# Keys projected first, the gate in a PSUM bank of its own, and the keys-values product behind the value product

## The chip, the core and the metric

The kernel runs on one core of a Trainium2 chip. The metric is the device time of one execution in microseconds. Before the change three runs took 1644.05, 1648.44 and 1649.09 us; the median is 1648.44.

## What is computed

Two blocks stand behind each other: linear attention with a decaying state, and a mixture of experts. The input has 8 sequences of 1024 rows of 128 numbers. Each of the two blocks is followed by a residual and a normalisation of the rows. The attention, cut to what matters, is:

```python
xn = layer_norm(x)                                   # (8, 1024, 128)
Q, K, V = xn @ WQ.T + bQ, xn @ WK.T + bK, xn @ WV.T + bV     # 16 heads of 64
gate = silu(xn @ Wg.T + bg)
alpha = sigmoid(alpha_logit)                         # one decay per head and key column
def step(h, qkv):                                    # over the rows in time
    q, k, v = qkv
    h = alpha[None, :, :, None] * h + k[:, :, :, None] * v[:, :, None, :]
    return h, einsum('bhi,bhij->bhj', q, h)
_, o = scan(step, zeros, (Q, K, V))
x = layernorm(x + x + (o * gate).reshape(...) @ WO.T + bO)
```

The second block adds a shared feed-forward layer and the two best of eight experts for each row, weighted by a softmax; then the rows are normalised again.

## The kernel before

The rows are cut into 16 groups of 512: four sequences times a chunk of 128 rows in time. The first eight groups are one half of the sequences, the last eight the other. The attention handles a group in eight passes, one for each pair of heads (`p` from 0 to 7). Pass number `n` is `8 g + p`. The recurrence is unrolled inside a chunk: scores of queries with keys, a mask, the product with the values, plus the contribution of the state that the chunk before left. Everything is float32. Each engine has its program written out by hand, and the engines meet through counting semaphores only; each engine executes its own instructions in the order written. There is no scheduler.

TensorE (PE) is software-pipelined by one pass. In pass `n` it does, in this order:

- `scores`: four transposes of the decayed keys `kd` into `ps_t` (L261, "the transposes"), then 32 small products of `kd` with the decayed queries `qd` into the two banks `ps_a` (L269, "the scores"). A wait for `qd_done` stands ahead of the transposes.
- the projections of the next pass: queries into `ps_qg` (L243), keys into `ps_kv` (L247), gate into `ps_qg` again (L249), values into `ps_kv` again (L252). The gate waits until ScalarE has read the queries out of `ps_qg` (`q_done`), the values wait until VectorE has read the keys out of `ps_kv` (`kd_done`).
- `outputs`: the state's part into `ps_o` (L279, "state times queries"), the product of keys and values that updates the state, into `ps_s` (L287, "keys times values"), and the masked scores times the values into `ps_o` (L294, "the value product").
- `project_o` (L304): the output projection of the pass before, into `ps_y`.

All eight PSUM banks are taken: `ps_qg`, `ps_kv`, two `ps_a`, `ps_t`, `ps_s`, `ps_o`, `ps_y`.

In a group's last pass (`p` = 7), called the turn here, the next rows have to be normalised and transposed first (L238, then ScalarE's copy `xnT`). There the order is: scores, transposes of the next rows, outputs, output projection of pass 6, then queries of the next group, output projection of pass 7, keys, gate, values. The next pass begins with its transposes.

VectorE (DVE) does, in pass `n`: the transposed keys with their decay (`kbar`, L607), the two masks (L772), the decayed keys of the next pass (`kd`, L601), the biased values (`v_sb`, L613), the state update (`next_state`, L783, two instructions), and the gated output (`gated`, `og`, L789). Between these it does the other work of some passes: in pass 0 the residual sum and its statistics, which end between passes 0 and 1; in pass 3 the statistics of the next rows (L584); in pass 4 the choice of experts, behind the state update and the gated output; in pass 5 gates and slots.

ScalarE (ACT) moves the queries (L419) and the gate with its Silu (L422) out of PSUM. GpSimd (POOL) makes `qd` from the queries in four multiplications (L486), which PE needs for the scores of the pass that follows; after them it scatters rows to memory in passes 5 to 7.

After the attention come a phase over the experts' tiles and a phase for the shared layer. They use the same PSUM banks under other names.

Of the kernel before, what the change touches and what calls it, by code (L numbers as in the profile page):

```python
# [17 lines left out]
ALU = mybir.AluOpType  # L18
ACT = mybir.ActivationFunctionType
AX = mybir.AxisListType  # L20

P = 128
DH = 64
HEADS = 16
NP = HEADS // 2
# [22 lines left out]
def attention_and_experts(nc, x, wq, wk, wv, wg, wo, bq, bk, bv, bg, bo, alpha_logit, gamma, beta,  # L48
# [11 lines left out]
    with ctx:  # L60
# [82 lines left out]
        ps_t, ps_s, ps_o, ps_y = (ps(n, [P, NB, P]) for n in ("ps_t", "ps_s", "ps_o", "ps_y"))  # L143
# [89 lines left out]
        def _(pe):  # L233
# [7 lines left out]
            def project_q(n, p):  # L241
                pe.wait_ge(gate_done, n)
                pe.matmul(ps_qg[:], wq_sb[:, p, :], flat(xnT), start=True, stop=True).then_inc(q_ready, 1)  # L243

            def project_kgv(n, p):
                pe.wait_ge(v_done, n)
                pe.matmul(flat(ps_kv), wk_sb[:, p, :], flat(xnT), start=True, stop=True).then_inc(k_ready, 1)  # L247
                pe.wait_ge(q_done, n + 1)
                pe.matmul(ps_qg[:], wg_sb[:, p, :], flat(xnT), start=True, stop=True).then_inc(g_ready, 1)  # L249
# [5 lines left out]
            def scores(n, u):  # L255

                pe.wait_ge(a_masked, 2 * n + 2)
                pe.wait_ge(qd_done, n + 1)
# [3 lines left out]
                last.then_inc(kT_ready, 1)  # L262

# [9 lines left out]
            def outputs(n, p, u, half):  # L273
# [8 lines left out]
                pe.wait_ge(kbar_done, n + 1)  # L282
                pe.wait_ge(v_done, n + 1)
                for b in range(NB):
                    for h in range(2):
                        own = slice(DH * h, DH * h + DH)
                        last = pe.matmul(ps_s[own, b, 0:DH], kbar[:, u, b, own], v_sb[:, u, b, own], start=True, stop=True,  # L287
                                         skip_group_check=True)
                last.then_inc(kv_ready, 1)

# [6 lines left out]
                last.then_inc(o_ready, 1)  # L297

# [13 lines left out]
            pe.wait_ge(xnT_done, 1)  # L312
            project_q(0, 0)
            pe.wait_ge(consts, ALL_CONSTS)
            project_kgv(0, 0)
# [25 lines left out]
            def group(half, g, first=False):  # L341
                for p in range(NP):
# [14 lines left out]
                    if p < NP - 1:  # L357
                        project_q(n + 1, p + 1)
                        project_kgv(n + 1, p + 1)
# [16 lines left out]
                    pe.wait_ge(xnT_done, g + 2)  # L376
                    project_q(n + 1, 0)
                    project_o(g, n, p, u)
                    project_kgv(n + 1, 0)
# [12 lines left out]
        def _(act):  # L392
# [22 lines left out]
            def projections(n, p, u):  # L415
# [6 lines left out]
                act.activation(flat(gate[:, u]), ps_qg[:], ACT.Silu, bias=bg_sb[:, p:p + 1]).then_inc(gate_done, 1)  # L422
# [814 lines left out]
```

## Time and profile before

| What | Value |
|---|---|
| median of three runs | 1648.44 us |
| the profiled execution | 1649.58 us |
| its span, first to last instruction | 1647.7 us |
| mean granted clock of TensorE | 0.978 |
| PE busy, 60 to 1240 us | 1141.16 of 1180.00 us |
| DVE busy, 60 to 1240 us | 752.03 us |
| POOL busy, 60 to 1240 us | 639.30 us |
| ACT busy, 60 to 1240 us | 257.85 us |

The profiled execution lies 1.14 us above the median of the runs and 1.9 us above its own span. The attention takes the stretch from the start to about 1207 us, the last scatters and tables follow, and from about 1252 us on the experts' tiles and the shared layer run. A group of the attention takes about 74 us: the transposes of the next rows start at 606.23 us in one group and at 680.19 us in the one after it.

In the rows further down, PE is TensorE's products and PEld its weight loads. A product of 128x512 or four of 128x128 is executed as several instructions, which a row joins as one with a count. Products overlap with the next weight load, and their ends are modelled; so starts are read, not ends. Where a product's row and its weight load start together, the product itself begins about 0.1 us later.

### The profile page before, as it was taken

To read this page: it belongs to the slowest core of one execution; us is meant where nothing else is said; L and a number is where in the kernel's file an instruction comes from. 1 tells how busy PE (TensorE), PEld (TensorE's weight loads), DVE (VectorE), ACT (ScalarE), POOL (GpSimd) and SP (SyncE) were. 2 spreads that over 40 slices of the span, in tenths; PEclk is the share of its full clock that TensorE was granted. 3 is DMA by queue.
4 is the path that set the end of the run, shared out by engine and by line. 5 is a ranking of instruction groups with operands and counts; after the bars stand their busy time and mean duration, and the time that the engine had idled before them with its cause. 6 is when DMAs were issued, how large, how long until landed. Compare 5 with 4: busy or idle time off the path is not lost. (4 is left out here: it accounts for less than half of the span.)

```text
span 1647.7 us, 46884 instructions
## 1 busy us (share of the span) xinstructions
PE 1533.7 (93%) x18603; PEld 1082.6 (66%) x18603; DVE 961.9 (58%) x2432; ACT 408.8 (25%) x903; POOL 866.9 (53%) x1051
## 2 busy tenths in 40 slices
PE   5999999999999999999999999999935999999896
PEld 3777677777777677777777777777732656565454
DVE  6656566666656566666656566666652333333487
ACT  1121212122221212121221222222212444444221
POOL 6445555555555554555555554655551445444465
PEclk9999999999999999999999999999966999999998
DMA  5000000000010000001000000001021222222354
GB/s 186 2 21 12 25 12 24 16 21 28 13 29 12 24 13 23 15 21 34 7 29 12 24 15 21 15 21 34 7 80 47 66 69 66 68 68 64 99 179 147
DMA packets 58036, 68.90 MB, mean 42 GB/s; under 512 B 10176, under 2 KB 42306, under 8 KB 57568
## 3 DMA queue, kind: packets, MB, share of 16 engines
q1 hardware_dynamic: 48480, 46.16, 9.1%
q0 software_dynamic: 8480, 17.13, 3.2%
q8 instruction: 153, 2.51, 0.6%
q10 hardware_dynamic: 864, 2.63, 0.5%
q14 instruction: 59, 0.48, 0.1%
HBM read 37.74 MB, written 28.66 MB: 40 GB/s over the span
## 5 line engine op out<-in xcount | busy, mean ns | idle before, releaser
L486 POOL TENSOR_TENSOR qd<-q_sb,q_decay 128x512 f32<-128x512 f32 (+3 forms) x516 | 430.3, 865 | 392.0 <-ACT q_sb L419 386.2
L419 ACT ACTIVATE q_sb<-ps_qg,bq_sb 128x512 f32<-128x512 f32 x129 | 88.6, 687 | 652.0 <-PE ps_qg L243 652.0
L1019 POOL DMA_INDIRECT y_dram<-ye,xs x136 | 133.6, 982 | 167.6 <-DVE ye L1008 157.8
L772 DVE TENSOR_TENSOR att<-ps_a,mask 128x512 int32<-128x512 int32 x256 | 164.5, 684 | 46.0 <-PE ps_a L269 46.0
L783 DVE SCALAR_TENSOR_TENSOR state<-state,pw,ps_s 64x256 f32<-64x256 f32 x256 | 122.6, 479 | 103.6 <-PE ps_s L287 101.5
L252 PEld LDWEIGHTS ps_kv<-wv_sb,xnT 128*128 128x128 f32 x1032 | 124.9, 191 | 88.0 <-DVE kd L601 88.0
L613 DVE TENSOR_TENSOR v_sb<-ps_kv,bv_sb 128x512 f32<-128x512 f32 x129 | 89.0, 690 | 142.5 <-PE ps_kv L252 142.5
L539 POOL DMA_INDIRECT xs_dram<-erows,slot x128 | 126.3, 987 | 68.6 <-issue 34.6
L252 PE MATMUL ps_kv<-wv_sb,xnT 128*128 128x128 f32 x1032 | 145.8, 284 | 1.1 <-DVE kd L601 1.0
L304 PE MATMUL ps_y<-wo_sb,og 128*128 128x128 f32 x1024 | 146.6, 286 | 0.0
L243 PE MATMUL ps_qg<-xnT,wq_sb 128*128 128x512 f32 x258 | 144.5, 642 | 1.0 <-issue 1.0
L249 PE MATMUL ps_qg<-xnT,wg_sb 128*128 128x512 f32 x258 | 143.4, 638 | 0.0
L304 PEld LDWEIGHTS ps_y<-wo_sb,og 128*128 128x128 f32 x1024 | 125.2, 191 | 26.8 <-issue 26.8
L601 DVE SCALAR_TENSOR_TENSOR kd<-ps_kv,bk_sb,k_decay 128x512 f32<-128x512 f32 x129 | 96.5, 748 | 76.9 <-PE ps_kv L247 76.3
L269 PE MATMUL ps_a<-qd,kd 64*32 64x128 f32 (+3 forms) x8192 | 140.3, 237 | 0.0
L279 PE MATMUL ps_o<-qd,state 128*128 128x128 f32 x1024 | 137.7, 277 | 0.0
L294 PE MATMUL ps_o<-att,v_sb 128*64 128x128 f32 x2048 | 133.9, 273 | 0.0
L247 PE MATMUL ps_kv<-xnT,wk_sb 128*128 128x512 f32 x258 | 132.5, 595 | 0.0
L269 PEld LDWEIGHTS ps_a<-qd,kd 64*32 64x32 f32 x8192 | 116.4, 105 | 23.2 <-issue 21.4
L422 ACT ACTIVATE gate<-ps_qg,bg_sb 128x512 f32<-128x512 f32 x129 | 88.7, 688 | 168.7 <-PE ps_qg L249 168.7
L279 PEld LDWEIGHTS ps_o<-qd,state 128*128 128x128 f32 x1024 | 124.6, 192 | 0.0
L607 DVE TENSOR_TENSOR kbar<-ps_t,kbar_decay 128x512 f32<-128x512 f32 x128 | 87.8, 686 | 48.0 <-PE ps_t L261 48.0
(177 smaller groups left out, 2174.7 us busy)
## 6 DMA issues: line engine op xcount, KB each, us to landing
xs<-xs_dram SPq DMA_DIRECT2D x144, 66.0 KB, 1.8
state<-y_dram SPq DMA_DIRECT2D x16, 512.0 KB, 3.8
x_in<-x SPq DMA_DIRECT2D x17, 256.0 KB, 3.4
x_res<-x SPq DMA_DIRECT2D x16, 256.0 KB, 3.4
x_dram<-erows SPq DMA_DIRECT2D x16, 256.0 KB, 2.8
kbar<-x_dram SPq DMA_DIRECT2D x16, 256.0 KB, 4.0
out<-v_sb SPq DMA_DIRECT2D x16, 256.0 KB, 2.2
xs_dram<-pad SPq DMA_DIRECT2D x39, 66.0 KB, 1.8
```

Source lines behind the costliest of these rows:

```text
L243: pe.matmul(ps_qg[:], wq_sb[:, p, :], flat(xnT), start=True, stop=True).then_inc(q_ready, 1)
L247: pe.matmul(flat(ps_kv), wk_sb[:, p, :], flat(xnT), start=True, stop=True).then_inc(k_ready, 1)
L249: pe.matmul(ps_qg[:], wg_sb[:, p, :], flat(xnT), start=True, stop=True).then_inc(g_ready, 1)
L252: last = pe.matmul(ps_kv[:, b, :], xnT[:, b, :], wv_sb[:, p, :], start=True, stop=True)
L269: last = pe.matmul(ps_a[h][keys, b, BL * a:P], kd[rows, u, b, keys], qd[a][rows, u, b, :], start=True, stop=True, skip_group_check=True)
L279: pe.matmul(ps_o[:, b, :], state[:, p, b, :], qd[0][:, u, b, :], start=(b == 0), stop=False, skip_group_check=True)
L294: last = pe.matmul(ps_o[DH * h:DH * h + DH, b, :], v_sb[:, u, b, DH * h:DH * h + DH], att[:, h, b, :], start=False, stop=(b == NB - 1), sk ...
L304: last = pe.matmul(ps_y[:, b, :], og[:, u, b, :], wo_sb[:, p, :], start=(p == 0 and b == 0), stop=(p == NP - 1 and b == NB - 1), skip_grou ...
L486: last = pool.tensor_tensor(qd[a][:, u], q_sb[:, u, :, BL * a:P], decay, ALU.mult)
L539: pool.indirect_dma_start(out=xs_dram, out_offset=bass.IndirectOffsetOnAxis(slot[:, b, k:k + 1].bitcast(U32), 0), in_=erows[:, b, k, :], i ...
L772: dve.tensor_tensor(att[:, h].bitcast(I32), ps_a[h][:].bitcast(I32), mask[:].unsqueeze(1).to_broadcast([P, NB, P]), ALU.bitwise_and)\
L1019: pool.indirect_dma_start(out=y_dram, out_offset=bass.IndirectOffsetOnAxis(xs[:, v, P:P + 1].bitcast(U32), 0), in_=ye[:, v, :], in_offset= ...
```

## The change

The gate gets the bank `ps_g`, which replaces `ps_s`. The keys-values product moves behind the value product and writes to the first 256 columns of `ps_kv`. The keys are projected ahead of the queries, and their product waits for the state update, since that now reads `ps_kv`. In `scores` the transposes stand ahead of the waits for masks and queries. At the turn the order becomes keys, output projection of pass 7, queries, gate, values. On DVE the gated output comes ahead of the state update. The diff, without the two lines that hand `ps_g` to the expert phase in place of `ps_s` and without three renamed calls:

```diff
-        ps_t, ps_s, ps_o, ps_y = (ps(n, [P, NB, P]) for n in ("ps_t", "ps_s", "ps_o", "ps_y"))
+        ps_t, ps_g, ps_o, ps_y = (ps(n, [P, NB, P]) for n in ("ps_t", "ps_g", "ps_o", "ps_y"))
+        kv_flat = ps_kv[:].rearrange("p b t -> p (b t)")
...
             def project_q(n, p):
+                pe.wait_ge(q_done, n)
+                pe.matmul(ps_qg[:], wq_sb[:, p, :], flat(xnT), start=True, stop=True).then_inc(q_ready, 1)
+
+            def project_k(n, p, states):
+                pe.wait_ge(v_done, n)
+                pe.wait_ge(state_done, states)
+                pe.matmul(flat(ps_kv), wk_sb[:, p, :], flat(xnT), start=True, stop=True).then_inc(k_ready, 1)
+
+            def project_gv(n, p):
                 pe.wait_ge(gate_done, n)
-                pe.matmul(ps_qg[:], wq_sb[:, p, :], flat(xnT), start=True, stop=True).then_inc(q_ready, 1)
-
-            def project_kgv(n, p):
-                pe.wait_ge(v_done, n)
-                pe.matmul(flat(ps_kv), wk_sb[:, p, :], flat(xnT), start=True, stop=True).then_inc(k_ready, 1)
-                pe.wait_ge(q_done, n + 1)
-                pe.matmul(ps_qg[:], wg_sb[:, p, :], flat(xnT), start=True, stop=True).then_inc(g_ready, 1)
+                pe.matmul(flat(ps_g), wg_sb[:, p, :], flat(xnT), start=True, stop=True).then_inc(g_ready, 1)
                 pe.wait_ge(kd_done, n + 1)
...
             def scores(n, u):
 
+                pe.wait_ge(kd_done, n + 1)
+                for b in range(NB):
+                    last = pe.transpose(ps_t[:, b, :], kd[:, u, b, :], ident[:])
+                last.then_inc(kT_ready, 1)
                 pe.wait_ge(a_masked, 2 * n + 2)
                 pe.wait_ge(qd_done, n + 1)
-                pe.wait_ge(kd_done, n + 1)
-                for b in range(NB):
-                    last = pe.transpose(ps_t[:, b, :], kd[:, u, b, :], ident[:])
-                last.then_inc(kT_ready, 1)
...
-                pe.wait_ge(kbar_done, n + 1)
                 pe.wait_ge(v_done, n + 1)
-                for b in range(NB):
-                    for h in range(2):
-                        own = slice(DH * h, DH * h + DH)
-                        last = pe.matmul(ps_s[own, b, 0:DH], kbar[:, u, b, own], v_sb[:, u, b, own], start=True, stop=True,
-                                         skip_group_check=True)
-                last.then_inc(kv_ready, 1)
-
                 pe.wait_ge(a_masked, 2 * n + 4)
...
+                pe.wait_ge(kbar_done, n + 1)
+                pe.wait_ge(v_done, n + 1 + (p < NP - 1))
+                for b in range(NB):
+                    for h in range(2):
+                        own = slice(DH * h, DH * h + DH)
+                        last = pe.matmul(kv_flat[own, DH * b:DH * b + DH], kbar[:, u, b, own], v_sb[:, u, b, own],
+                                         start=True, stop=True, skip_group_check=True)
+                last.then_inc(kv_ready, 1)
...
                     if p < NP - 1:
+                        project_k(n + 1, p + 1, n)
                         project_q(n + 1, p + 1)
-                        project_kgv(n + 1, p + 1)
+                        project_gv(n + 1, p + 1)
...
                     pe.wait_ge(xnT_done, g + 2)
+                    project_k(n + 1, 0, n + 1)
+                    project_o(g, n, p, u)
                     project_q(n + 1, 0)
-                    project_o(g, n, p, u)
-                    project_kgv(n + 1, 0)
...
-                act.activation(flat(gate[:, u]), ps_qg[:], ACT.Silu, bias=bg_sb[:, p:p + 1]).then_inc(gate_done, 1)
+                act.activation(flat(gate[:, u]), flat(ps_g), ACT.Silu, bias=bg_sb[:, p:p + 1]).then_inc(gate_done, 1)
...
-                            last = dve.scalar_tensor_tensor(s, s, pw[rows, 7, 0, p:p + 1], ps_s[rows, :, 0:DH], ALU.mult, ALU.add)
+                            last = dve.scalar_tensor_tensor(s, s, pw[rows, 7, 0, p:p + 1],
+                                                              kv_flat[rows, 0:NB * DH].rearrange("p (b j) -> p b j", b=NB), ALU.mult, ALU.add)
...
-                        next_state()
+                        gated()
...
-                        gated()
+                        next_state()
...
+                    gated()
                     next_state()
-                    gated()
```

On PE, a pass in the middle of a group (line numbers of the changed kernel are its own; each row is an instruction, its output, inputs and tile, with the semaphores that it waits on). Before:

```order
L243 MATMUL ps_qg<-xnT,wq_sb 128x512 [waits gate_done]
L247 MATMUL ps_kv<-xnT,wk_sb 128x512 [waits v_done]
L249 MATMUL ps_qg<-xnT,wg_sb 128x512 [waits q_done]
L252 MATMUL ps_kv<-wv_sb,xnT 128x128 [waits kd_done]
L279 MATMUL ps_o<-qd,state 128x128 [waits state_done,state_zero,og_done]
L287 MATMUL ps_s<-v_sb,kbar 64x64 [waits v_done,kbar_done]
L294 MATMUL ps_o<-att,v_sb 64x128 [waits a_masked]
L304 MATMUL ps_y<-wo_sb,og 128x128 [waits og_done]
```

And now:

```order
L249 MATMUL ps_kv<-xnT,wk_sb 128x512 [waits state_done,v_done]
L244 MATMUL ps_qg<-xnT,wq_sb 128x512 [waits q_done]
L253 MATMUL ps_g<-xnT,wg_sb 128x512 [waits gate_done]
L256 MATMUL ps_kv<-wv_sb,xnT 128x128 [waits kd_done]
L283 MATMUL ps_o<-qd,state 128x128 [waits state_done,state_zero,og_done]
L290 MATMUL ps_o<-att,v_sb 64x128 [waits a_masked,v_done]
L300 MATMUL ps_kv<-v_sb,kbar 64x64 [waits v_done,kbar_done]
L309 MATMUL ps_y<-wo_sb,og 128x128 [waits og_done]
```

The keys have moved ahead of the queries; the gate waits on its own last reader instead of on the queries'; the keys-values product stands behind the value product and writes `ps_kv`.

On PE, the turn between two groups, from the output projection of pass 6 to the first scores of the next group. Before:

```order
L304 MATMUL ps_y<-wo_sb,og 128x128 [waits og_done]
L243 MATMUL ps_qg<-xnT,wq_sb 128x512 [waits gate_done,xnT_done]
L304 MATMUL ps_y<-wo_sb,og 128x128 [waits og_done]
L247 MATMUL ps_kv<-xnT,wk_sb 128x512 [waits v_done]
L249 MATMUL ps_qg<-xnT,wg_sb 128x512 [waits q_done]
L252 MATMUL ps_kv<-wv_sb,xnT 128x128 [waits kd_done]
L261 MATMUL ps_t<-ident,kd 128x128 [waits qd_done,kd_done,a_masked,xnT_done]
L269 MATMUL ps_a<-qd,kd 32x128 x2
```

And now:

```order
L309 MATMUL ps_y<-wo_sb,og 128x128 [waits og_done]
L249 MATMUL ps_kv<-xnT,wk_sb 128x512 [waits state_done,v_done,xnT_done]
L309 MATMUL ps_y<-wo_sb,og 128x128 [waits og_done]
L244 MATMUL ps_qg<-xnT,wq_sb 128x512 [waits q_done]
L253 MATMUL ps_g<-xnT,wg_sb 128x512 [waits gate_done]
L256 MATMUL ps_kv<-wv_sb,xnT 128x128 [waits kd_done]
L263 MATMUL ps_t<-ident,kd 128x128 [waits kd_done,xnT_done]
L273 MATMUL ps_a<-qd,kd 32x128 [waits qd_done,a_masked]
```

The queries have gone from the first place to the place behind the output projection of pass 7. The keys stand first and wait for `state_done`. The wait for `qd_done` has moved from the transposes to the scores.

On DVE, the turn from the transposed keys to the state update. Before:

```order
L607 TENSOR_TENSOR kbar<-ps_t,kbar_decay 128x512 [waits kT_ready]
L772 TENSOR_TENSOR att<-ps_a,mask 128x512 [waits a_ready]
L772 TENSOR_TENSOR att<-ps_a,mask 128x512
L783 SCALAR_TENSOR_TENSOR state<-state,pw,ps_s 64x4x64 [waits kv_ready,state_zero]
L783 SCALAR_TENSOR_TENSOR state<-state,pw,ps_s 64x4x64
L789 TENSOR_TENSOR og<-ps_o,gate 128x512 [waits gate_done,o_ready]
```

And now:

```order
L615 TENSOR_TENSOR kbar<-ps_t,kbar_decay 128x512 [waits kT_ready]
L780 TENSOR_TENSOR att<-ps_a,mask 128x512 [waits a_ready]
L780 TENSOR_TENSOR att<-ps_a,mask 128x512
L798 TENSOR_TENSOR og<-ps_o,gate 128x512 [waits gate_done,o_ready]
L791 SCALAR_TENSOR_TENSOR state<-state,pw,ps_kv 64x4x64 [waits kv_ready,state_zero]
L791 SCALAR_TENSOR_TENSOR state<-state,pw,ps_kv 64x4x64
```

The gated output, which waits for the value product, stands ahead of the state update, which waits for the keys-values product.

## Rows read from the trace of the kernel before

**Rows 1.** the page: its first line, and TensorE in part 1 (busy us, share, instructions)
```profile
span 1647.7 us, 46884 instructions
...
PE 1533.7 (93%) x18603; PEld 1082.6 (66%) x18603; DVE 961.9 (58%) x2432; ACT 408.8 (25%) x903; POOL 866.9 (53%) x1051
```

**Rows 2.** waits from 100 to 1200 us: waiter, line, releaser; us, times, longest us
```profile
PEld ps_kv L252 <- DVE kd L601: 79.7, 119, 0.8
PEld ps_qg L249 <- ACT q_sb L419: 78.5, 105, 0.7
```

**Rows 3.** TensorE's own waits over the whole program, same columns
```profile
PE ps_t L261 <- POOL qd L486: 10.2, 16, 0.7
```

**Rows 4.** timeline of one pass: start us, us, engine, line, out<-in, count [idle before <-releaser]
```profile
653.35 1.29 DVE L772 TENSOR_TENSOR att<-ps_a,mask 128x512 int32<-128x512 int32 x2 [0.32 <-PE ps_a L269]
...
654.09 1.02 PE L247 MATMUL ps_kv<-xnT,wk_sb 128*128 128x512 f32 x2
...
655.03 0.30 PEld L249 LDWEIGHTS ps_qg<-xnT,wg_sb 128*128 128x128 f32 x2 [0.75 <-ACT q_sb L419]
...
655.15 0.75 DVE L601 SCALAR_TENSOR_TENSOR kd<-ps_kv,bk_sb,k_decay 128x512 f32<-128x512 f32 x1 [0.23 <-PE ps_kv L247]
655.96 0.97 PEld L252 LDWEIGHTS ps_kv<-wv_sb,xnT 128*128 128x128 f32 x8 [0.63 <-DVE kd L601]
...
656.95 1.06 PE L279 MATMUL ps_o<-qd,state 128*128 128x128 f32 x8
```

**Rows 5.** timeline of one turn between groups, PE, DVE, ACT and POOL
```profile
607.71 0.69 PE L287 MATMUL ps_s<-v_sb,kbar 128*64 128x64 f32 x16
...
608.23 1.05 PE L294 MATMUL ps_o<-att,v_sb 128*64 128x128 f32 x16
608.51 0.98 DVE L783 SCALAR_TENSOR_TENSOR state<-state,pw,ps_s 64x256 f32<-64x256 f32 x2 [0.79 <-PE ps_s L287]
...
609.52 0.69 DVE L789 TENSOR_TENSOR og<-ps_o,gate 128x512 f32<-128x512 f32 x1
...
610.20 1.02 PE L243 MATMUL ps_qg<-xnT,wq_sb 128*128 128x512 f32 x2
...
611.06 1.05 PE L304 MATMUL ps_y<-wo_sb,og 128*128 128x128 f32 x8
...
611.26 0.69 ACT L419 ACTIVATE q_sb<-ps_qg,bq_sb 128x512 f32<-128x512 f32 x1 [3.50 <-PE ps_qg L243]
...
611.95 1.02 PE L247 MATMUL ps_kv<-xnT,wk_sb 128*128 128x512 f32 x2
612.03 3.33 POOL L486 TENSOR_TENSOR qd<-q_sb,q_decay 128x512 f32<-128x512 f32 x4 [5.78 <-ACT q_sb L419]
...
615.62 0.63 PE L261 MATMUL ps_t<-ident,kd 128*128 128x128 f32 x4 [0.64 <-POOL qd L486]
...
616.17 1.20 PE L269 MATMUL ps_a<-qd,kd 64*32 64x128 f32 x64
```

**Rows 6.** timeline of DVE in two passes with work beside attention
```profile
627.20 0.75 DVE L601 SCALAR_TENSOR_TENSOR kd<-ps_kv,bk_sb,k_decay 128x512 f32<-128x512 f32 x1
...
644.68 0.86 DVE L584 BATCH_NORM_STATS2 bst<-x_in 128x6 f32<-128x128 f32 x4
645.46 0.73 DVE L601 SCALAR_TENSOR_TENSOR kd<-ps_kv,bk_sb,k_decay 128x512 f32<-128x512 f32 x1
```

**Rows 7.** timeline of PE in the last phase, around two waits
```profile
1589.92 1.12 PE L1089 MATMUL ps_qg<-x1T_all,s_sb 128*128 128x512 f32 x2 [1.94 <-DVE state L1152]
...
1608.67 1.85 PE L1089 MATMUL ps_qg<-x1T_all,s_sb 128*128 128x512 f32 x2 [1.90 <-DVE state L1152]
1610.32 1.91 PE L1090 MATMUL ps_a<-x1T_all,s_sb 128*128 128x512 f32 x2
1612.02 1.19 PE L1089 MATMUL ps_kv<-x1T_all,s_sb 128*128 128x512 f32 x2
```

**Rows 8.** a window in the last phase: us, busy of each engine, clock, DMA
```profile
1609.00:1612.00 3.00, 3.00 (x4) 1.01 (x3) 2.56 (x8) 0.31 (x1) 0.42 (x1) 0.50 0.91 297
```

More of the change, by code:

```diff
@@ L255, in scores @@
             def scores(n, u):
-                pe.wait_ge(a_masked, 2 * n + 2)
-                pe.wait_ge(qd_done, n + 1)
                 pe.wait_ge(kd_done, n + 1)
@@ L262, in scores @@
                 last.then_inc(kT_ready, 1)
+                pe.wait_ge(a_masked, 2 * n + 2)
+                pe.wait_ge(qd_done, n + 1)
                 for b in range(NB):
@@ L312, in _ @@
             pe.wait_ge(xnT_done, 1)
+            project_k(0, 0, 0)
             project_q(0, 0)
             pe.wait_ge(consts, ALL_CONSTS)
-            project_kgv(0, 0)
+            project_gv(0, 0)
             pe.wait_ge(spread_done, 1)
@@ L376, in group @@
                     pe.wait_ge(xnT_done, g + 2)
+                    project_k(n + 1, 0, n + 1)
+                    project_o(g, n, p, u)
                     project_q(n + 1, 0)
-                    project_o(g, n, p, u)
-                    project_kgv(n + 1, 0)
+                    project_gv(n + 1, 0)
             group(0, 0, first=True)
@@ L863, in attention_and_experts @@
         ye = sb("ye", [P, RING, P])
-        ps_x, ps_up, ps_h, ps_out = [ps_t, ps_s], [ps_qg, ps_kv], ps_a, [ps_o, ps_y]
+        ps_x, ps_up, ps_h, ps_out = [ps_t, ps_g], [ps_qg, ps_kv], ps_a, [ps_o, ps_y]
         xs_loaded, y_sent = ([sem(f"{n}{u}") for u in range(RING)] for n in ("xs_loaded", "y_sent"))
```

## The prediction

> **What bounds the kernel now.** I read the page first: PE is busy for 93% of the span [rows 1], and no other engine comes near. Then the waits. Against PE's products hardly any stand, but against its weight loads two stand in nearly every pass: the gate's load waits for ScalarE's queries (78.5 us, 105 times) and the values' load for VectorE's keys (79.7 us, 119 times) [rows 2]. These sums aren't lost time, since the product before still runs meanwhile; how much is lost must be read from the starts. Then one pass in the timeline: from the start of the keys' product at 654.09 to that of the state's product at 656.95 are 2.86 us for three steps, keys, gate and values [rows 4]. At the turn, where no such wait bites, a step of 512 columns takes 0.86 us (610.20 to 611.06) [rows 5]. Three of these are 2.58 us, so the two waits cost 0.28 us a pass. Last the turn itself: there the transposes wait for POOL's `qd`, 16 waits of at most 0.7 us, 10.2 us in all [rows 3]. Fifteen of these are the turns between the 16 groups. So PE sets the time, less two short waits in a pass, and at the turn the chain queries, ScalarE, POOL sets it.
>
> **The passes: a gain.** The gate has its own bank and no longer waits for the queries. The keys stand a step earlier, so `kd` starts as soon as DVE is through with the masks: 653.35 + 1.29 = 654.64, and ends 0.75 later, at 655.39 [rows 4]. Without waits the values' product would start at 656.95 - 0.28 - 0.86 = 655.81. So both waits go in a pass without further work on DVE, and all 0.28 us are gained. The queries come 0.86 later, but the scores that need them are most of a pass away and POOL takes 3.33 us [rows 5]; that stays hidden.
> In three passes of each group DVE is late by itself, and the gain is taken as nothing. In pass 3 the statistics of the next rows (0.86 us) stand ahead of `kd`, which starts right behind them with no wait for PE [rows 6]. In pass 1 `kd` starts at 627.20 without idle time before it [rows 6], at the end of a chain of residual sum, statistics, outputs and state. In pass 5 the choice of experts is ahead, which now stands behind a later state update (0.4 us later, worked out below for the turn). At best these three gain 0.28 as well, at worst they lose a tenth or two; nothing is the middle.
> So of seven passes four gain 0.28 us: 1.12 us a group, 16 groups, 17.9 us.
> The moved product costs nothing by itself: it has the same sixteen instructions, its new wait for `v_sb` is covered by two products, and the next pass's keys, which now wait for the state update, come behind an output projection, transposes and scores, some 2.5 us in all.
>
> **The turn: a loss.** The queries move from the first place to the third. I follow [rows 5]. The value product takes the place of keys times values and loads at about 607.75; with the 0.06 us to its first product and 1.05 us of its row it ends near 608.9. DVE hears of it 0.1 us later and does the gated output, 0.69 us, then the state update, 0.98 us, until about 610.65 (before, both were through at 609.52 + 0.69 = 610.21: this is the 0.4 us). The keys could have started at 610.20, the place of the queries before; they wait for the state until about 610.78, which is 0.58 us. Behind them stands the output projection, so the queries start 0.86 + 0.89 us later (the steps 610.20 to 611.06 to 611.95), 2.33 us behind their old place. The chain behind is as long as before: 1.06 us to ScalarE's start, 0.77 to POOL's, 3.33 of POOL. Against it the transposes, from 615.62 to the scores at 616.17, are now done during the wait; I count 0.59 us from the weight load. The scores start 2.33 - 0.59 = 1.74 us later. Bounds: if the state came in time, 1.16; if the transposes' saving failed, 2.33. I take 1.74, as each piece has its own row. Fifteen turns make 26.1 us.
> At the head of the program one step more lies before the first queries, and at the tail the last values come some 0.4 us later; together I take 0.7 us.
> Without a change of clock the sum is 26.1 + 0.7 - 17.9 = 8.9 us more.
>
> **The clock.** Between the transposes and the scores of the turn PE would be idle for about 2.2 us (values at 614.25, transposes at 615.1 and ended at 615.7, scores at 617.9, by the same steps). Before, its waits there are 0.7 us at most [rows 3]. The nearest rows are in the last phase: after a wait of 1.94 us the products kept their pace, after one of 1.90 us three of them came at half pace [rows 7], and the granted clock was 0.50 in that stretch [rows 8], which is 1.2 GHz instead of 2.4. Its price: 1.65 and 1.70 us for two steps of 0.86 [rows 7], so 1.63 us. One wait in two of nearly this length lost the clock, and the new one is a little longer. I take half of the fifteen turns: 7.5 times 1.63, or 12.2 us. The bounds are none (0) and all fifteen (24.5).
> [...]
>
> **Sum.** The profiled execution took 1649.58 us, 1.14 more than the median of the runs. 1649.6 + 8.9 + 12.2 = 1670.7; on the median of the runs that is 1669.6, and I say 1669.
>
> **Rivals.**
> *The clock holds.* The same sum without its last term: 1657.3 on the median. For it speaks the wait of 1.94 us that did no harm, against it that of 1.90.
> *Faster: the passes outweigh the turn.* If all seven passes gain, that is 112 times 0.28, or 31.4 us; if at the turn the state is in time, the loss is 15 times 1.16, or 17.4. Then the time is 1648.4 - 31.4 + 17.4 = 1634.4. It decides at the price of a turn: with 17.9 us gained, anything under 1.2 us a turn and no lost clock makes the kernel faster. For it speaks that the two waits of [rows 2] stand in nearly every pass; against it the full row of `qd`, 3.33 us on POOL, which nothing in the change makes shorter.
> The Trainium skill stands on this rival's side: "Perfetto Trace Analysis", section "Matmuls", advises to let independent products rotate through different PSUM banks, so that emptying one overlaps the next. By that the gate's own bank gains; but the same rule speaks against the keys-values product, which gives up a bank of its own, and the 0.58 us of the turn is that.
> *No change to be told.* Gains of 1.6 us a group, as one of the late passes gains too and others gain a little more than counted, against turns of 1.7: 1648 to 1650.
> *The waits only move.* If `kd` were late in every pass because the masks stand ahead of it, only the gate's wait would go, some 0.18 of the 0.28 (its product starts 0.1 behind its load at 655.03, where 654.09 + 0.86 was possible [rows 4]). Then four passes gain 0.72 us a group, 11.5 in all, and the time is 6.4 above the sum: 1676.
>
> **How the numbers follow.** Clock lost at some turns, with the waits moved or not: 0.55 and 0.05. Clock holds: 0.20. No change: 0.12. Faster: 0.08. A measurement of this kernel can tell about 0.3% from no change, 4.9 us. Slower by more than that are the first two kinds, 0.80, less a little at the lower edge, plus a little of the others: 0.79. Within 0.3%: 0.13. Faster: 0.08. The forecast's own range, with half to all of the turns' clock and turns of 1.5 to 2 us, is 1661 to 1684. For 8 in 10 it must take in the clock that holds, and the edge of no change: 1650 to 1684.
>
> **What would show it.** Right: in the profile after, the two waits of [rows 2] are gone or small, and an undisturbed pass is 0.28 us shorter; the wait for `qd` stands before the scores, at fifteen turns, with some 2 us each, and the transposes lie ahead of it; at the turn the keys' load waits for DVE's state update for some half a microsecond; the granted clock shows stretches at 0.50 behind about half of the turns. Wrong: a group takes less than 74 us; the wait for `qd` is under 1.2 us; the values still wait for `kd` in undisturbed passes; or the clock stays at 1.00 throughout the attention, which takes 12 us off.

## The result

The kernel became slower: 1664.78 us in the median of five runs (1663.59 to 1665.51) against 1648.44 (1644.05 to 1649.3), a ratio of 1.0106 with an interval of 1.0092 to 1.0119. The forecast was 1669 with a range of 1650 to 1684. The profiled execution took 1664.29 us, before it was 1649.58; the two are 14.7 us apart.

The page of the kernel after, its first line and TensorE's part (compare [rows 1]):

```profile
span 1662.4 us, 47125 instructions
...
PE 1519.1 (91%) x18603; PEld 1115.9 (67%) x18603; DVE 946.7 (57%) x2432; ACT 408.6 (25%) x903; POOL 866.2 (52%) x1051
```

PE is busy for 14.6 us less and the span is 14.7 us longer, so PE stands idle for 29.3 us more. TensorE's own waits over the whole program, waiter, line, releaser, then us, times, longest, name the place of most of it (compare [rows 3]):

```profile
PE ps_a L273 <- POOL qd L494: 32.2, 17, 2.1
...
PE ps_kv L249 <- DVE state L791: 3.3, 16, 0.2
```

and its weight loads' waits from 100 to 1200 us (compare [rows 2]):

```profile
PEld ps_kv L256 <- DVE kd L609: 57.9, 98, 1.0
PEld ps_g L253 <- issue: 56.9, 236, 0.5
```

The gate no longer waits for the queries ("issue" is idle time in which the engine waited for nothing that the profile shows). The wait for `qd` is three times what it was. But the values' load still shows a wait for `kd` in most passes, with 57.9 us where it had 79.7. Whether that one costs anything can't be read here; it is read from the starts. One pass in the timeline, start us, us, engine, line, out<-in, count, first PE, then its weight load for the values:

```profile
661.64 1.06 PE L273 MATMUL ps_a<-qd,kd 64*32 64x128 f32 x64
662.63 1.12 PE L249 MATMUL ps_kv<-xnT,wk_sb 128*128 128x512 f32 x2
663.60 1.02 PE L244 MATMUL ps_qg<-xnT,wq_sb 128*128 128x512 f32 x2
664.45 1.02 PE L253 MATMUL ps_g<-xnT,wg_sb 128*128 128x512 f32 x2
665.31 1.05 PE L256 MATMUL ps_kv<-wv_sb,xnT 128*128 128x128 f32 x8
666.20 1.06 PE L283 MATMUL ps_o<-qd,state 128*128 128x128 f32 x8
...
665.11 1.06 PEld L256 LDWEIGHTS ps_kv<-wv_sb,xnT 128*128 128x128 f32 x8 [0.47 <-DVE kd L609]
```

The load at 665.11 stood idle for 0.47 us, and yet queries, gate and values start 0.85 and 0.86 us apart, which is the pace without waits, and the state's product 0.89 later. The product ahead was still running while the loader waited. Before, from the keys' product to the state's there were three such steps and 0.28 us on top [rows 4]; now the three steps from the queries to the state's product take 2.60 (663.60 to 666.20), 0.26 less than the 2.86 before.

The turn between two groups, PE, then DVE, ACT and POOL (compare [rows 5]):

```profile
616.02 1.16 PE L309 MATMUL ps_y<-wo_sb,og 128*128 128x128 f32 x8
617.38 1.10 PE L249 MATMUL ps_kv<-xnT,wk_sb 128*128 128x512 f32 x2 [0.20 <-DVE state L791]
618.32 1.05 PE L309 MATMUL ps_y<-wo_sb,og 128*128 128x128 f32 x8
619.21 1.02 PE L244 MATMUL ps_qg<-xnT,wq_sb 128*128 128x512 f32 x2
...
621.82 0.60 PE L263 MATMUL ps_t<-ident,kd 128*128 128x128 f32 x4
624.51 1.72 PE L273 MATMUL ps_a<-qd,kd 64*32 64x128 f32 x64 [2.09 <-POOL qd L494]
626.16 2.07 PE L249 MATMUL ps_kv<-xnT,wk_sb 128*128 128x512 f32 x2
...
616.27 0.96 DVE L791 SCALAR_TENSOR_TENSOR state<-state,pw,ps_kv 64x256 f32<-64x256 f32 x2
...
620.27 0.69 ACT L427 ACTIVATE q_sb<-ps_qg,bq_sb 128x512 f32<-128x512 f32 x1 [5.86 <-PE ps_qg L244]
...
621.04 3.32 POOL L494 TENSOR_TENSOR qd<-q_sb,q_decay 128x512 f32<-128x512 f32 x4 [6.90 <-ACT q_sb L427]
```

Pass 6's output projection is at 616.02 and the queries at 619.21, 3.19 us; before, the queries at 610.20 [rows 5] stood right behind it, 1.00 after its start:

```profile
609.20 1.16 PE L304 MATMUL ps_y<-wo_sb,og 128*128 128x128 f32 x8
```

The transposes are through early, and PE stands still for 2.09 us until POOL has `qd`. Then the scores and the keys take 1.72 and 2.07 us instead of 1.06 and 1.10. Two windows around it (us, busy of PE, PEld, DVE, ACT, POOL, then the granted clock, DMA share, GB/s) say why:

```profile
620.00:624.60 4.60, 2.51 (x23) 1.75 (x29) 1.29 (x2) 1.37 (x2) 3.40 (x5) 1.00 0.00 0
624.80:628.10 3.30, 3.30 (x59) 1.88 (x40) 1.29 (x2) 0.00 (x0) 1.69 (x2) 0.50 0.12 41
```

**Where the time went.** From one pass's scores to the next's, median over the groups, in us. The turn is pass 7 with the border between the groups; the row of after leaves out the passes at half clock.

| | 0 | 1 | 2 | 3 | 4 | 5 | 6 | turn |
|---|---|---|---|---|---|---|---|---|
| before | 8.02 | 8.82 | 9.26 | 9.87 | 8.82 | 9.27 | 8.83 | 11.06 |
| after | 7.63 | 8.84 | 9.00 | 9.87 | 8.56 | 9.25 | 8.64 | 12.62 |

The seven passes gain 1.10 us a group, 17.6 in 16 groups. Fifteen turns lose 1.56 each, 23.4. Behind six of the fifteen turns the clock stands at 0.50 for 3.4 us, and pass 0 takes 9.26 instead of 7.63: 6 times 1.63, 9.8 us. Together 15.6; from the first scores to the last the attention took 1171.2 before and 1186.5 now, 15.3 more. The rest of the program changed by less than 1 us.

### The profile page after: what moved, and what is told of

Its sections match the earlier page's. It is cut to its first block and busy times, and to the rows that moved or that the text cites. A ratio compares the mean times of both kernels' runs of the same rounds, so it can differ in the third digit from the quotient of the medians.

```text
span 1662.4 us, 47125 instructions
## 1 busy us (share of the span) xinstructions
PE 1519.1 (91%) x18603; PEld 1115.9 (67%) x18603; DVE 946.7 (57%) x2432; ACT 408.6 (25%) x903; POOL 866.2 (52%) x1051
## 5 line engine op out<-in xcount | busy, mean ns | idle before, releaser
L256 PEld LDWEIGHTS ps_kv<-wv_sb,xnT 128*128 128x128 f32 x1032 | 131.7, 191 | 81.0 <-DVE kd L609 61.8
L798 DVE TENSOR_TENSOR og<-ps_o,gate 128x512 f32<-128x512 f32 x128 | 88.3, 689 | 137.6 <-PE ps_o L290 137.4
L249 PE MATMUL ps_kv<-xnT,wk_sb 128*128 128x512 f32 x258 | 151.2, 669 | 4.3 <-DVE state L791 3.3
L256 PE MATMUL ps_kv<-wv_sb,xnT 128*128 128x128 f32 x1032 | 141.0, 280 | 2.7 <-DVE kd L609 0.2
L290 PE MATMUL ps_o<-att,v_sb 128*64 128x128 f32 x2048 | 140.1, 279 | 1.9 <-DVE att L780 0.3
L309 PEld LDWEIGHTS ps_y<-wo_sb,og 128*128 128x128 f32 x1024 | 125.2, 191 | 15.3 <-issue 7.7
L244 PE MATMUL ps_qg<-xnT,wq_sb 128*128 128x512 f32 x258 | 133.7, 600 | 0.0
L253 PE MATMUL ps_g<-xnT,wg_sb 128*128 128x512 f32 x258 | 132.6, 596 | 0.0
L791 DVE SCALAR_TENSOR_TENSOR state<-state,pw,ps_kv 64x256 f32<-64x256 f32 x256 | 121.6, 475 | 1.9
L290 PEld LDWEIGHTS ps_o<-att,v_sb 128*64 128x64 f32 x2048 | 109.6, 136 | 17.9 <-issue 4.4
```

What stands on the lines that cost most here:

```text
L253: pe.matmul(flat(ps_g), wg_sb[:, p, :], flat(xnT), start=True, stop=True).then_inc(g_ready, 1)
L256: last = pe.matmul(ps_kv[:, b, :], xnT[:, b, :], wv_sb[:, p, :], start=True, stop=True)
L290: last = pe.matmul(ps_o[DH * h:DH * h + DH, b, :], v_sb[:, u, b, DH * h:DH * h + DH], att[:, h, b, :], start=False, stop=(b == NB - 1), sk ...
L309: last = pe.matmul(ps_y[:, b, :], og[:, u, b, :], wo_sb[:, p, :], start=(p == 0 and b == 0), stop=(p == NP - 1 and b == NB - 1), skip_grou ...
```

## The experiments

The question is whether the three terms (passes, turn, clock) are separate causes and of that size, and which part of the change carries each. "Attention" below is the time from the first scores to the last in the profiled execution: 1171.2 before, 1186.5 after. The kernel before was timed again beside each set of runs, with medians of 1646.17, 1643.66 and 1645.55 us, and each ratio is to that; the expected times count from the 1664.8 and 1648.4 above. A difference of two or three microseconds between a total here and one above can be that alone.

### The queries first at the turn alone

```
-                    project_k(n + 1, 0, n + 1)
-                    project_o(g, n, p, u)
                     project_q(n + 1, 0)
+                    project_o(g, n, p, u)
+                    project_k(n + 1, 0, n + 1)
                     project_gv(n + 1, 0)
```

> The changed kernel with one line moved: at the turn the queries are projected first again, then the output projection of pass 7, then the keys. My theory (the queries' late place at the turn makes the scores wait for qd, and the idle time costs the clock): the scores of the next group start 1.06 + 0.77 + 3.33 + 0.22 = 5.38 us behind the queries, which start 1.0 us behind the output projection of pass 6; a turn takes about 10.5 us instead of 12.62, the wait for qd is about 0.5 us, the granted clock stays at 1.00 in the attention, and the passes keep their gain of 1.09 us a group. Time: 1664.8 - 15 x 2.15 - 9.8 = 1623 us. Rival (the shared bank of keys, values and their product is what the turn loses, through the keys' wait for the state): the turn stays above 12 us and the time above 1655. Rival (lost clock has nothing to do with the turn's wait): about 1632.

Measured 1617.04 us (1616.49 to 1617.61), ratio to before 0.9826 [0.981, 0.9843]; attention 1143.5. The turn takes 10.43, the passes are those of the table's second row, and the clock doesn't fall in the attention. PE at the turn, then POOL:

```profile
596.64 1.02 PE L244 MATMUL ps_qg<-xnT,wq_sb 128*128 128x512 f32 x2
597.50 1.05 PE L309 MATMUL ps_y<-wo_sb,og 128*128 128x128 f32 x8
598.39 1.02 PE L249 MATMUL ps_kv<-xnT,wk_sb 128*128 128x512 f32 x2
...
601.94 1.06 PE L273 MATMUL ps_a<-qd,kd 64*32 64x128 f32 x64
...
598.47 3.32 POOL L494 TENSOR_TENSOR qd<-q_sb,q_decay 128x512 f32<-128x512 f32 x4 [4.70 <-ACT q_sb L427]
```

The profile shows no wait for `qd` at these turns any more: the order of three projections at 15 of 128 places is what made the kernel slow. `qd` is still the last to come, though. It is there at 601.79 and the scores start 0.15 later, at 601.94, which is also the distance at the turn that waits (621.04 + 3.32 = 624.36, scores at 624.51). The time was 6 us better than expected: turn and passes came as expected, and 4.8 us lie behind the attention (444.5 us from the last scores to the end, 449.3 in the profile after), where the edit changes nothing.

### The queries ahead of both output projections

```
-                    project_o(g, n - 1, p - 1, 1 - u)
                     pe.wait_ge(xnT_done, g + 2)
-                    project_k(n + 1, 0, n + 1)
-                    project_o(g, n, p, u)
                     project_q(n + 1, 0)
+                    project_o(g, n - 1, p - 1, 1 - u)
+                    project_o(g, n, p, u)
+                    project_k(n + 1, 0, n + 1)
                     project_gv(n + 1, 0)
```

> As the run with the queries first at the turn, but they stand ahead of both output projections. My theory: qd comes 1.0 us earlier still and is no longer what the scores wait for; PE runs through, the turn takes what its products take, about 10.0 us, and the time is about 1616 us. Rival (the chain over POOL isn't the bound of the turn once the queries are first): the same time as the run before, within 3 us.

Measured 1616.12 (1615.48 to 1619.88), ratio 0.9827 [0.9807, 0.9847]; attention 1142.2, turn 10.28. No difference in time from the last kernel can be told. The theory said 1616 and the rival the time of that kernel, so the total doesn't decide between them; the turn does. It gains 0.15 us, not the 0.4 that the theory counted: so little of the turn was still bound by POOL once the queries stood first. Pass 0 gives back 0.08 of it (7.70).

### Something for PE to do in the wait

Two products of 128x512 between the transposes and the scores of pass 0, into a bank that is free then; nobody reads them.

```
+                if fill:
+                    for _ in range(2):
+                        pe.matmul(flat(ps_o), wq_sb[:, 0, :], flat(xnT), start=True, stop=True)
                 pe.wait_ge(a_masked, 2 * n + 2)
...
-                    scores(n, u)
+                    scores(n, u, fill=(p == 0 and not first))
```

> The changed kernel with two needless products of 128x512 into the output bank between the transposes and the scores of a group's first pass; nobody reads them. They take 1.72 us of the wait of 2.09 us for qd. My theory on the clock: it falls because PE is idle there, so with the fill the granted clock stays at 1.00 through the attention, a turn still takes 12.62 us, no first pass takes 9.26, and the time falls by 6 x 1.63 = 9.8 us to 1655. Rival (the first pass is sometimes long for another reason): the first passes of 9.26 stay and the time is 1665. Rival (the fill delays the scores): turns longer than 12.62, up to 13.0, and 1655 to 1661.

Measured 1655.1 (1652.81 to 1655.29), ratio 1.0052 [1.0034, 1.007]; attention 1177.1, that is 9.4 less than after. The turn stays at 12.63, pass 0 is 7.62 or 7.63 behind every turn and the clock never falls in the attention. The wait that is left over the program, and one turn of PE:

```profile
PE ps_a L276 <- POOL qd L497: 6.5, 17, 0.6
```

```profile
692.08 0.60 PE L263 MATMUL ps_t<-ident,kd 128*128 128x128 f32 x4
692.52 1.88 PE L267 MATMUL ps_o<-xnT,wq_sb 128*128 128x512 f32 x4
694.78 1.06 PE L276 MATMUL ps_a<-qd,kd 64*32 64x128 f32 x64 [0.37 <-POOL qd L497]
```

The scores start when they did, but at full pace. So the clock term is a cost of PE standing still and separate from the 1.56 us: doing useless work in the wait made the attention 9.4 us shorter, against 9.8 for the six falls.

### The keys no longer wait for the state at the turn

At pass 7 the keys-values product is written to the gate's bank, which is free there, so the keys of the next group don't wait for the state update.

```
+                if p == NP - 1:
+                    pe.wait_ge(gate_done, n + 1)
...
-                        last = pe.matmul(kv_flat[own, DH * b:DH * b + DH], kbar[:, u, b, own], v_sb[:, u, b, own],
+                        last = pe.matmul((kv_flat if p < NP - 1 else g_flat)[own, DH * b:DH * b + DH], kbar[:, u, b, own], v_sb[:, u, b, own],
...
-                    project_k(n + 1, 0, n + 1)
+                    project_k(n + 1, 0, n)
                     project_o(g, n, p, u)
                     project_q(n + 1, 0)
+                    pe.wait_ge(state_done, n + 1)
                     project_gv(n + 1, 0)
```

> The changed kernel, but at the turn alone the keys-values product goes into the gate's bank, so the next keys don't wait for the state update (the gate does, two steps later). It takes away the shared bank's part of the turn. My theory: of the queries' delay of 2.19 us at the turn, 0.44 are the keys' wait for the state; a turn takes 12.2 us instead of 12.62, the wait for qd stays at some 2.1 us, and the clock is lost about as often: 1664.8 - 6.6 = 1658 us. Rival (the shared bank is the main loss of the turn): turns of 11 us, no clock lost, below 1640.

Measured 1662.28 (1659.82 to 1664.5), ratio 1.0103 [1.0086, 1.012]; attention 1186.6. The turn takes 12.18, 0.44 less, as expected. That is 6.6 us, and the time shows none of it, since the clock now falls behind ten of the fifteen turns: four more at 1.63 are 6.5. Two turns of this kernel:

```profile
624.36 1.75 PE L274 MATMUL ps_a<-qd,kd 64*32 64x128 f32 x64 [2.08 <-POOL qd L498]
...
700.13 1.06 PE L274 MATMUL ps_a<-qd,kd 64*32 64x128 f32 x64 [2.09 <-POOL qd L498]
```

and two windows, behind the first and around the second:

```profile
624.60:628.00 3.40, 3.40 (x67) 1.98 (x45) 1.29 (x2) 0.00 (x0) 1.74 (x2) 0.50 0.12 40
699.00:702.40 3.40, 2.27 (x67) 1.58 (x68) 1.07 (x2) 0.00 (x0) 2.93 (x4) 1.00 0.08 23
```

The waits are alike to a hundredth; one loses the clock and one doesn't. The expected 1658 left the count of six as it was, and that was the miss.

### The transposes: moved alone, and moved back

In the kernel before, the transposes go ahead of the waits for `qd` and the masks; nothing else changes. In the kernel after, the reverse.

```
-                pe.wait_ge(a_masked, 2 * n + 2)
-                pe.wait_ge(qd_done, n + 1)
                 pe.wait_ge(kd_done, n + 1)
...
                 last.then_inc(kT_ready, 1)
+                pe.wait_ge(a_masked, 2 * n + 2)
+                pe.wait_ge(qd_done, n + 1)
```

> The kernel before with one part of the change alone: in the scores the transposes stand ahead of the waits for masks and queries. My theory: the turn's wait for qd is partly used for the transposes, 0.55 to 0.59 us a turn, 15 turns: 8.3 to 8.9 us less, 1640 us; passes unchanged. Rival (PE's transposes cost nothing at the turn already, since their weight load was ahead): no change, 1648.

Measured 1632.12 (1629.34 to 1635.64), ratio 0.992 [0.9897, 0.9944]; attention 1158.6, 12.7 less than before. The turn takes 10.38 (0.68 less) and pass 0 7.88 (0.14 less), the others are unchanged: 15 times 0.68 and 16 times 0.14 are 12.4. The 0.14 lie in the scores of pass 0, from whose start to the next product it is 1.00 us where it was 1.13. The expectation of 1640 was 8 too high. It counted some 8.5 for the turns, which gained 10.2, and left out pass 0, which gained 2.2: together about 4. The runs of the kernel before were 2.3 faster here (1646.17) than those it started from; the last 2 or so lie outside the attention and were not explained. One turn, PE, then POOL:

```profile
609.52 0.60 PE L259 MATMUL ps_t<-ident,kd 128*128 128x128 f32 x4
610.21 1.06 PE L269 MATMUL ps_a<-qd,kd 64*32 64x128 f32 x64
...
606.74 3.32 POOL L486 TENSOR_TENSOR qd<-q_sb,q_decay 128x512 f32<-128x512 f32 x4 [5.78 <-ACT q_sb L419]
```

> The changed kernel with the transposes again behind the waits for masks and queries. My theory: the turn grows by the 0.6 us that the transposes took out of the wait, to 13.2 us, 15 turns: 9 us; PE is then idle for 2.7 us at the turn and the clock is lost more often, between 6 and 15 times: 1674 to 1689 us. Rival (the transposes' place doesn't count while PE waits anyway): 1665.

Measured 1680.6 (1676.22 to 1683.98), ratio 1.0216 [1.0191, 1.0241]; attention 1203.0. The turn takes 13.28, 0.66 more. The wait, over the program:

```profile
PE ps_t L265 <- POOL qd L494: 46.5, 33, 2.7
```

Fifteen of the 33 are the turns, with 2.62 to 2.72 us each, and sixteen stand before the transposes of pass 1, with 0.26 to 0.28. The clock falls at nine of the fifteen turns. So the place of the transposes is worth about 0.67 us a turn in both orders. In the passes it is worth little here: at full clock pass 0 takes 7.93 to 8.09, 0.3 to 0.5 longer than in the kernel after, but pass 1 takes 8.56, 0.28 less, so most of what pass 0 loses is no longer waited for in pass 1.

### The gate's own bank alone

The order of before (queries, keys, gate, values) in all passes; the gate keeps its own bank, and product and transposes stay where the change put them. The excerpt shows the difference from the first experiment's kernel.

```
-                        project_k(n + 1, p + 1, n)
                         project_q(n + 1, p + 1)
+                        project_k(n + 1, p + 1, n)
                         project_gv(n + 1, p + 1)
```

> As the run with the queries first at the turn, but queries ahead of keys in all other passes too: the gate's own bank is left as the only change to the projections. Theory A (each wait has its own share of the 0.28 us; the own bank alone saves the gate's 0.18): an undisturbed pass takes 8.66 us, time about 1617 + 6 = 1623. Theory B (the values wait for kd anyway, 1.06 + 0.75 + 0.05 us behind the keys; without the gate's wait the values' wait takes over all of it): undisturbed passes take 8.82 as before the change, time about 1634. I hold B.

Measured 1634.2 (1632.04 to 1638.47), ratio 0.9946 [0.9926, 0.9966]; attention 1160.4. Passes 2, 4 and 6 take 9.25, 8.82 and 8.87, as before to a few hundredths; pass 0 has the 0.14 of the transposes. The weight loads' wait from 100 to 1200 us, then keys', state's and output projection's products of one pass 4:

```profile
PEld ps_kv L256 <- DVE kd L609: 100.6, 120, 1.0
```

```profile
648.75 1.02 PE L249 MATMUL ps_kv<-xnT,wk_sb 128*128 128x512 f32 x2
...
651.61 1.06 PE L283 MATMUL ps_o<-qd,state 128*128 128x128 f32 x8
...
654.09 1.16 PE L309 MATMUL ps_y<-wo_sb,og 128*128 128x128 f32 x8
```

The bank alone gains nothing: from the keys' product to the state's it is 2.86 us, as before [rows 4]. The values still wait for `kd`, and their weight load's wait has grown from 79.7 to 100.6 us, where the gate's for the queries is gone. Nor does the moved keys-values product cost anything in these passes: from the state's product to the output projection it is 2.48 us, and it was 2.48 before (656.95 to 659.43).

### The keys first alone

The keys first again in the passes, and the gate back in the queries' bank. The excerpt shows the difference from the first experiment's kernel, whose turn it shares; the queries' wait and ScalarE's line, which follow the bank, are not shown.

```
             def project_gv(n, p):
-                pe.wait_ge(gate_done, n)
-                pe.matmul(flat(ps_g), wg_sb[:, p, :], flat(xnT), start=True, stop=True).then_inc(g_ready, 1)
+                pe.wait_ge(q_done, n + 1)
+                pe.matmul(ps_qg[:], wg_sb[:, p, :], flat(xnT), start=True, stop=True).then_inc(g_ready, 1)
```

> As the run with the queries first at the turn, but the gate goes back into the bank of the queries and waits for ScalarE's copy of them: keys first without the gate's own bank. Theory B of the own bank (the two parts only gain together): the gate can't start before 1.06 + 0.69 + 0.05 us behind the queries' product, some 0.94 to 1.04 us later than with its own bank; an undisturbed pass takes about 9.6 us instead of 8.56, 6.2 us a group, 1617 + 100 = 1717 us. Theory A (the gate's wait is worth its 0.18): 8.75 a pass, about 1635.

Measured 1720.92 (1720.54 and 1721.3), ratio 1.0457 [1.0435, 1.048]. An undisturbed pass takes 9.61. The weight loads' wait from 100 to 1200 us, and PE's own over the program:

```profile
PEld ps_qg L253 <- ACT q_sb L427: 157.4, 98, 1.6
```

```profile
PE ps_qg L253 <- ACT q_sb L427: 88.0, 113, 0.9
```

With the queries directly ahead of the gate in one bank, PE itself waits for ScalarE in nearly every pass: 9.61 is 1.05 us over the 8.56 with both parts, and 0.79 over the 8.82 before the change. Neither part gains alone: against the kernel before, the order without the bank costs 0.79 a pass, the bank without the order gives 0, both give 0.26.

### VectorE's work beside the attention

The kernel with the queries first at the turn (the excerpt shows the difference from it), and two pieces of DVE's work moved to right behind the value copy: the next rows' statistics in pass 3, which stood just ahead of `kd`, and the choice of experts, which stood at the end of pass 4 and so ahead of `kd` in pass 5.

```
-                    if p == 3:
-                        x_statistics(g + 1)
...
                             biased_logits(g - 1)
+                        if p == 3:
+                            x_statistics(g + 1)
+                        if p == CHOICE and not first:
+                            best_indices()
+                            choices(g - 1)
...
-                        if p == CHOICE and not first:
-                            best_indices()
-                            choices(g - 1)
```

> As the run with the queries first at the turn, and on DVE two pieces moved out of the way of kd: the statistics of the next rows in pass 3 and the choice of experts of pass 4 both stand right behind the biased values. My theory (in passes 3 and 5 the values wait for DVE's own queue, not for PE): pass 3 falls from 9.87 to about 9.4 us, pass 5 from 9.25 to about 9.0, the others stay; 0.7 us a group, 1617 - 11 = 1606 us. Rival (these passes are long by their logits and ranks alone): unchanged, 1617.

Measured 1605.5 (1605.2 to 1608.16), ratio 0.9767 [0.9751, 0.9784]; attention 1132.6. Pass 3 takes 9.45 (9.87) and pass 5 9.01 (9.25). Pass 6 was expected to stay and takes 8.56 (8.64), so it too was held by that work. DVE in pass 3, with the statistics at L592 behind the value copy, where DVE would otherwise stand idle:

```profile
626.84 0.69 DVE L621 TENSOR_TENSOR v_sb<-ps_kv,bv_sb 128x512 f32<-128x512 f32 x1 [1.61 <-PE ps_kv L256]
627.63 0.19 DVE L769 TENSOR_TENSOR lg<-ps_t,rb_sb 128x32 f32<-128x32 f32 x1
627.74 0.86 DVE L592 BATCH_NORM_STATS2 bst<-x_in 128x6 f32<-128x128 f32 x4
629.66 0.69 DVE L798 TENSOR_TENSOR og<-ps_o,gate 128x512 f32<-128x512 f32 x1 [1.06 <-PE ps_o L290]
```

The same was then done for the statistics of the residual sum, from pass 0 to pass 1 (only the lines added on DVE are shown):

```
+                        if p == 1 and not first:
+                            dve.wait_ge(z_done, g)
+                            statistics(z, bst1, z_parts)
+                            dve.wait_ge(z_parts, g)
+                            aggregate(bst1, mv1, z_stats)
```

> As the run with DVE work moved, and the statistics of the residual sum go from pass 0 to pass 1, behind the biased values, with POOL's root of them behind the queries' decay. My theory (pass 1 is long by DVE's queue of pass 0): pass 1 falls from 8.84 to about 8.56, 0.28 us a group, 4.2 us: 1605.5 - 4 = 1601 us. Rival (the later root delays the rows of the residual and with them a transposition in pass 2): pass 2 grows and the time is 1605 or more.

Measured 1603.8 (1601.72 to 1607.03), ratio 0.9741 [0.9724, 0.9759]. Pass 1 falls from 8.84 to 8.56 and the attention to 1128.5, 4.1 us less. The total shows only 1.7 us less, which can't be told from no gain: the runs spread over 5.3 us, and the slowest of them, the profiled one, has a fall of the clock of 3.4 us in its last phase that the last kernel doesn't have. The gain in the attention is shown, that in the total isn't. These two are the best versions found, 2.3 and 2.6% faster than the kernel before. The first group of the kernel after, which has no rows of experts yet, shows the same without an edit: its passes 1, 2, 4, 5 and 6 take 8.56 to 8.57, 0.26 less than the 8.82 that a pass without extra work took before.

## Why the prediction came out as it did

**The passes.** Forecast 1.12 us a group, measured 1.10. Four passes gain and three don't, as told: dve_work_moved and z_statistics_moved show that it was DVE that held passes 1, 3 and 5. But the sum agrees partly by chance. The two waits were worth 0.26 in passes 2 and 4 and 0.19 in pass 6, a little under the 0.28; pass 0 gained 0.39, and 0.14 of that are the transposes (old_transposes_early), which the forecast credited to the turn alone.

**The turn.** Forecast 1.74, measured 1.56. Counted from the scores of pass 7, the queries start 7.32 us behind where they were 5.09 behind: 2.23 later, not 2.33. The state update was ready sooner: it ends 2.70 us behind the start of the value product (614.53 to 617.23) where 2.84 were counted, so the keys' wait for it cost 0.44 and not 0.58. product_in_gate_bank measures that wait by itself, 12.62 to 12.18. From the queries to the scores it is 5.30 us where it was 5.97: the transposes saved 0.67 and not 0.59, as in the two runs that move them alone (0.68 and 0.66).

**The clock.** Forecast 7.5 falls of 1.63, measured 6 of 1.63: 9.8 us instead of 12.2. The price of one was right to the hundredth; the rows that it came from show two products at half pace and a third, with 1.19, near to full pace, where the forecast speaks of three [rows 7]. fill_the_wait shows that the term exists and what it costs. The count is the weakest step: it was taken from two rows of the last phase, and that six came so near to 7.5 is luck, as product_in_gate_bank has ten with the same wait. The Trainium skill, "TensorE: Matmul & The Clock Gate", section "Loop structure matters more than you think", says that TensorE stays warm while its products follow back to back and goes cold when a loop makes it wait long between them. fill_the_wait agrees in direction: with the wait filled the granted clock stays at 1.00 behind all fifteen turns. Of the fifteen open waits of 2.09 us, six lost it.

These two terms, 15 times 0.18 and 2.4, make 5.1 us by which the forecast was high. The passes gained 0.3 less than forecast, and the 0.7 us for head and tail don't show: the three measured terms sum to 15.6. Between the profiled executions the change cost 14.7 us where 21.1 were forecast. The medians lie 16.3 apart, and the 1669 is only 4 us high, since the profiled execution of before lay 1.14 above the median of its runs and that of after 0.5 below.

**The signs.** The wait for `qd` before the scores, with 2.09 us at fifteen turns, and the stretches at 0.50 came as told. The keys' wait for the state shows as 0.20 us in the rows and not as half a microsecond, though it costs 0.44: here too the distance of the starts tells, and the wait's own row doesn't. One sign was chosen badly: "the two waits gone or small" holds for the gate's alone. The values' load still waits for `kd` in 98 passes, at up to 1 us, and in undisturbed passes loses nothing by it. By that sign the forecast would have been called wrong where it was right; only the distance of the starts decides.

**The rivals.** *The waits only move* priced the gate's wait alone at 0.18 a pass. own_bank_queries_first shows 0: with the gate's wait gone, the values' wait takes over its time. "Perfetto Trace Analysis" of the Trainium skill, section "Matmuls", advises to rotate independent products through different PSUM banks. Here that gains only once the keys stand first, and at the turn the bank shared by keys and the keys-values product costs 0.44 us. *Faster* would have needed a turn of less than 1.2 us, and the first experiment shows how near that was: with the queries first a turn is 0.63 shorter than before instead of 1.56 longer, and the kernel is 1.7% faster than before.

## What to carry to other kernels

When an order is changed inside a loop, look at the one iteration in which the chain is not hidden: here 15 of 128 passes turned a gain of 17 us into a loss of 16, and could be given an order of their own. Count a wait of TensorE twice, for its length and for the half-pace stretch that may follow, and where it can't be removed, fill it. Read what a weight load's wait costs from the distance between the starts of the products, not from the sum of the waits.

## What the runs showed of the hardware

A wait of 2.08 to 2.09 us of PE lost the clock at six turns of fifteen in one kernel and at ten in another, in each in a regular pattern (two or three turns apart in the first, two of every three in the second). At these sixteen the granted clock falls to 0.50 some 0.15 to 0.89 us after the products start again, stays there for 3.41 us and costs 1.63. Waits of 2.62 to 2.72 us (transposes_behind_wait) lost it at nine turns of fifteen, again for 3.41 us. At four of these nine the fall begins in the wait, 0.27 to 0.50 us before the products start again, so it is not their return that brings it. No fall in the attention followed the waits of 0.7 us and less in the kernel before or those of 0.6 and less that fill_the_wait leaves. What decides between two equal waits is not settled by these runs.

The time from the last scores to the end of the program differs by some 7 us between kernels that have the same instructions there (443.2 us in own_bank_queries_first, 450.2 before). It was not traced to one cause: in its last phase the profile before has a fall of the clock for 3.4 us that old_transposes_early (444.0) doesn't have, and 5.5 us of waits for the state against 2.7. For effects of this size the attention's own length was the better measure than the total.
